# Latent attention: O^T transposed between the projections, O at the end of a step, one long exponential

### What does this kernel compute?

```python
d_qk = D_H + D_HR                      # 8 + 4, 16 heads
c_q = x @ W_DQ
Qc = (c_q @ W_UQ)...; Qr = rope(c_q @ W_QR)
c_kv = x @ W_DKV
Kc = (c_kv @ W_UK)...; Kr = rope(x @ W_KR) broadcast to the heads
V = (c_kv @ W_UV)...
scores = clip(einsum('bhqd,bhkd->bhqk', [Qc Qr], [Kc Kr]), -80, 80)
scores = where(causal, scores, -inf)
weights = softmax(scores / sqrt(d_qk))
attn = einsum('bhqk,bhkd->bhqd', weights, V)
x = x + attn @ W_O                     # the input of all this is layernorm(x)
```

### What was edited?

TensorE's four transposes of `OT` go from the start of the next step to the end of the same step, between the projection of the second and of the first sequence of a pair. VectorE's reciprocal and product for `O` go with them, behind the residual addition. The first batch's scores pass through one exponential of 2048 columns instead of two of 1024, and ScalarE takes the second batch's O^T between the two exponentials of the other batch.

```diff
 pe_mla:
-                pe.wait_ge(m["exp"].sem, m["exp"].at(4 * s + 2 * b))
+                pe.wait_ge(m["exp"].sem, m["exp"].at(3 * s + b))
...
             if soft is not None:
                 scores(0)
-            if outp is not None:
-                pe.wait_ge(m["OT"].sem, m["OT"].at(2 * outp + 2))
-                for c in range(4):
-                    mm = pe.transpose(B2[:, c * 128:(c + 1) * 128],
-                                      OT[:, c // 2, c % 2 * 128:(c % 2 + 1) * 128], id32[:])
-                mm.then_inc(m["OTt"].sem, 1)
...
                 pe.matmul(PB[:, 1, 0:MEND], xnT[:, 1, :], w_mla[:], start=True, stop=True)
+            if vals is not None:
+                pe.wait_ge(m["OT"].sem, m["OT"].at(2 * vals + 2))
+                for c in range(4):
+                    mm = pe.transpose(B2[:, c * 128:(c + 1) * 128],
+                                      OT[:, c // 2, c % 2 * 128:(c % 2 + 1) * 128], id32[:])
+                mm.then_inc(m["OTt"].sem, 1)
+            if proj is not None:
                 if split is not None:
                     pe.wait_ge(m["k2"].sem, m["k2"].at(split + 1))
                 pe.matmul(PB[:, 0, 0:MEND], xnT[:, 0, :], w_mla[:], start=True, stop=True
 act_mla:
-                for u in range(2):
-                    act.activation(PP[s % 2][:, b, 2 * u:2 * u + 2]...
+                for u in halves:
+                    h = slice(2 * u, 4 if b == 0 else 2 * u + 2)
+                    act.activation(PP[s % 2][:, b, h]...
...
-                exps(0)
+                exps(0, (0,))
...
-                exps(1)
+                exps(1, (0,))
             if vals is not None:
                 take(1)
+            if soft is not None:
+                exps(1, (1,))
 dve_mla:
-                v.wait_ge(m["exp"].sem, m["exp"].at(4 * s + i + 1))
+                v.wait_ge(m["exp"].sem, m["exp"].at(3 * s + max(i, 1)))
...
-            if outp is not None:
-                s = outp
-                (reciprocal and product for O, behind the statistics)
...
                 v.tensor_tensor(X[:, 2 * s:2 * s + 2, :], B3[:, 0:256]..., ALU.add).then_inc(m["took"].sem, 1)
+            if vals is not None:
+                s = vals
+                v.wait_ge(m["OTt"].sem, m["OTt"].at(s + 1))
+                v.wait_ge(m["O"].sem, m["O"].at(s))
+                ot = B2[:].rearrange("t (h r) -> t h r", r=16)
+                v.reciprocal(rden[:], ot[:, :, DH]).then_inc(m["rden"].sem, 1)
+                v.wait_ge(m["rden"].sem, m["rden"].at(s + 1))
+                v.wait_ge(m["xo_ps"].sem, m["xo_ps"].at(g + 3))
+                v.tensor_tensor(O[:]..., ot[:, :, 0:DH], rden[:]..., ALU.mult).then_inc(m["O"].sem, 1)
```

More of the change, by code:

```diff
@@ L293, in act_mla, with exps @@
             m = mla
-            def exps(b):
+            def exps(b, halves=(0, 1)):
                 s = soft
@@ L298, in exps @@
                 act.wait_ge(m["PV"].sem, m["PV"].at(2 * s - 2))
-                for u in range(2):
-                    act.activation(PP[s % 2][:, b, 2 * u:2 * u + 2].rearrange("k j g q -> k (j g q)"),
-                                   SS[:, 2 * u:2 * u + 2].rearrange("k j g q -> k (j g q)"),
+                for u in halves:
+                    h = slice(2 * u, 4 if b == 0 else 2 * u + 2)
+                    act.activation(PP[s % 2][:, b, h].rearrange("k j g q -> k (j g q)"),
+                                   SS[:, h].rearrange("k j g q -> k (j g q)"),
                                    ACT.Exp, scale=SCALE_MLA).then_inc(m["exp"].sem, 1)
@@ L420, in dve_mla @@
                                 X[:, 2 * s:2 * s + 2, :], ALU.add).then_inc(m["took"].sem, 1)
+            if vals is not None:
[6 more added lines that the diff above has]
+                v.wait_ge(m["xo_ps"].sem, m["xo_ps"].at(g + 3))
+                v.tensor_tensor(O[:].rearrange("t b (h d) -> t (b h) d", d=DH), ot[:, :, 0:DH],
+                                rden[:].unsqueeze(2).broadcast_to([128, 2 * H, DH]), ALU.mult
+                                ).then_inc(m["O"].sem, 1)
         def pool_mla(po, g, norm, proj, split, soft, vals, outp):
```

### Where does the old version spend its time?

One profiled execution on the slowest core, in us unless ns is written; L12 is line 12 of the kernel. 1 busy time (PEld: TensorE's weight loads), 2 busy tenths in 40 slices (PEclk: granted clock), 3 DMA queues, 4 the chain that ended last, 5 costly groups with the idle time before them and its releaser, 6 DMA issues.

```text
span 1420.3 us, 52077 instructions
## 1 busy us (share of the span) xinstructions
PE 1234.2 (87%) x19272; PEld 821.1 (58%) x19272; DVE 1200.0 (84%) x3130; ACT 991.2 (70%) x1912; POOL 800.6 (56%) x1252
## 2 busy tenths in 40 slices
PE   4889888884899999999999999986999969888897
PEld 2566666663677777777777777763455433333333
DVE  3899999984799999998888888881787779999999
ACT  2888888884688888888888888873445435555555
POOL 3788888852256666654444444444333236666666
PEclk9999999996799999999999999998999979999999
DMA  7200000000000000000000000000000000000000
GB/s 165 67 3 3 3 3 3 3 3 1 2 3 3 3 2 3 3 6 14 18 17 13 17 17 13 17 3 1 1 0 0 0 3 17 17 15 17 17 17 19
DMA packets 25697, 18.80 MB, mean 13 GB/s; under 512 B 3889, under 2 KB 22817, under 8 KB 25505
## 3 DMA queue, kind: packets, MB, share of 16 engines
q1 hardware_dynamic: 25504, 16.00, 4.3%
HBM read 11.80 MB, written 4.19 MB: 11 GB/s over the span
## 4 chain that ended last, share of the span: by engine, by line
PE 36%; DVE 23%; issue 21%; POOL 11%; ACT 6%; DVEq 1%; POOLq 1%; SPq 0%; ACTq 0%; DMA 0%
DVE V L1267 6%; PE B L225 5%; PE SS L966 4%; PE B L988 4%; DVE negm L729 3%; PE PB L567 3%; PE PB L254 2%; PE PB L286 2%; DVE V L1237 2%; ACT QKT L717 2%; PE B L549 2%; POOL r L867 2%; POOL rstdc L824 2%; PE PB L289 2%; PE B L278 2%
## 5 line engine op out<-in xcount | busy, mean ns | idle before, releaser
L729 DVE TENSOR_REDUCE negm<-SS 128x8 bf16<-128x1024 f32 (+1 forms) x256 | 302.1, 1180 | 39.1 <-PE SS L506 37.2
L859 POOL TENSOR_TENSOR r<-r,mvc 128x256 f32<-128x256 f32 x64 | 39.2, 613 | 209.2 <-DVE mvc L811 209.2
L514 PE MATMUL SS<-mT,sel 32*128 32x128 bf16 (+1 forms) x2048 | 151.6, 223 | 0.9 <-ACT T L648 0.9
L518 PE MATMUL SS<-QKT 32*128 32x128 f16 (+1 forms) x2048 | 144.2, 216 | 0.0
L1191 PE MATMUL SS<-w_e,P 128*128 128x512 f32 x256 | 121.5, 619 | 16.3 <-DVE V L1267 15.2
L1224 POOL TENSOR_TENSOR P<-P 128x512 f32<-128x512 f32 x64 | 82.1, 1283 | 86.1 <-ACT P L1208 86.1
L506 PE MATMUL SS<-QKT 32*128 32x128 f16 (+1 forms) x2048 | 101.9, 216 | 17.9 <-DVE negm L729 10.0
L518 PEld LDWEIGHTS SS<-QKT 32*128 32x128 f16 (+1 forms) x2048 | 110.1, 111 | 0.2
L514 PEld LDWEIGHTS SS<-mT,sel 32*128 32x128 bf16 (+1 forms) x2048 | 106.6, 110 | 2.0 <-ACT T L648 1.6
L506 PEld LDWEIGHTS SS<-QKT 32*128 32x128 f16 x2048 | 72.4, 93 | 46.6 <-DVE negm L729 30.1
L1191 PEld LDWEIGHTS SS<-w_e,P 128*128 128x128 f32 x256 | 47.4, 195 | 86.7 <-issue 49.8
(11 more groups left out here) (221 smaller groups left out, 3825.7 us busy)
## 6 DMA issues: line engine op xcount, KB each, us to landing
out_dram<-O SPq DMA_DIRECT2D x64, 64.0 KB, 1.5
cx<-in_ctx SPq DMA_DIRECT2D x32, 120.0 KB, 2.1
mask_rows<-in_mask_Bx1xS2x_bk SPq DMA_DIRECT2D x1, 960.0 KB, 12.3
w_f<-in_L_xattn_ffW SPq DMA_DIRECT2D x2, 256.0 KB, 3.4
X<-in_x SPq DMA_DIRECT2D x1, 256.0 KB, 2.9
gb<-in_L_xattn_g SPq DMA_DIRECT2D x3, 64.0 KB, 5.4
gb<-in_L_xattn_b SPq DMA_DIRECT2D x3, 64.0 KB, 6.1
id<-in_c_ident SPq DMA_DIRECT2D x1, 64.0 KB, 2.4
```

Of the source, the lines that this page charges most:

```text
L514: pe.matmul(SS[0:nkt, 2 + j % 2, h, :], sel[r, NG * bt + h, 0:nkt], mT[r, :], start=True, stop=False)
L518: mm = pe.matmul(SS[0:nkt, 2 + j % 2, h, :], QKT[r, p, bt, 1, h, 0:nkt], QKT[r, p, bt, 0, h, :], start=False, stop=True)
L729: v.tensor_reduce(negm[:, 2 * u:2 * u + 2, NG * b:NG * b + NG], SS[:, 0:2, :, 0:nk], AX, ALU.max, negate=True).then_inc(pa["max"].sem, 1)
```

### How long did it take before?

| | us |
|---|---|
| median of 3 runs | 1428.86 |
| the profiled execution | 1422.12 |
| its span | 1420.3 |
| busy in the span: PE, DVE, ACT, POOL | 1234.2, 1200.0, 991.2, 800.6 |
| busy from 100 to 200 us: PE, DVE, ACT, POOL | 89.19, 93.35, 82.57, 87.05 |

### Did it help?

The edit cost 2.6% of the run time.

The kernel after took 1464.29 us (median of 4 runs, 1463.04 to 1467.16) against 1428.96 us before; the ratio is 1.0259, with a 95% interval from 1.0230 to 1.0287. It is 35 us slower, where no change was forecast.

A forecast was written before the change was run, and what follows sets the result against it. A VectorE-ScalarE loop was taken to set the 9.22 us step; gains of 0.46 us against 0.42 (VectorE) and about 0.5 (TensorE) cancel within 0.1 us, so -2 to +1 us over 33 steps: 1427 us, range 1416 to 1438.

The forecast's parts named there:

- the low part comes 0.46 us earlier: Between rotary and low part on VectorE: reciprocal and O leave, so the low part starts at about 142.76 instead of 143.22.
- VectorE's wait for V: Ahead of VectorE's low part: it needs V, done at 142.72, so VectorE has to wait there anyhow.
- those 0.46 us: Per latent-attention step: the gain from the earlier low part, with 0.42 us paid back at the step's end.
- a loop through VectorE and ScalarE: Latent-attention step of 9.22 us: rotary, ScalarE's high part and V, low part, four clips, residual, next rotary set the pace.
- The tail: Step's end on VectorE: 0.36 + 0.42 us plus a hand-over, 0.82, where it idled 0.40; 0.42 paid back.
- 33 steps: Latent attention: about 33 steps at 9.22 us, expected 9.15 to 9.25 after, together -2 to +1 us.
- The long exponential: ScalarE: the longer exponential saves perhaps 0.1 us, but off the loop that sets the pace.
- The strongest way to slower: Step's end: transposes and O run serially, rotary 0.3 us later, 10 us in all, to 1439; slower by over 0.5%: 0.21.

### Why was the prediction wrong?

**The main cause: GpSimd's subtraction is caught behind VectorE's clip.** Taking O out of the front of the step lets VectorE reach the second batch's first clip 0.43 us earlier after the rotary (2.18 us instead of 2.61). GpSimd's second low-part subtraction, that of the rotary keys, has not moved (2.22 us after the rotary, before 2.21), so the clip now comes ahead of it, by 0.04 us (156.26 against 156.30). While the clip runs, the subtraction stands: 1.44 us instead of 0.40. TensorE's transposes of queries and keys need its result, and their wait for it came to 57.7 us over the phase, against 2.8 in two steps before; VectorE in turn waited 33.6 us for these transposes, against 3.3 in three steps before. With only a wait added that lets the subtraction go first, the kernel took 1428.88 us instead of 1464.29, and the last pair's rotary started at 317.6 us instead of 345.0 (before: 307.1). So 27.4 of the 37.9 us that this phase lost go with the collision. Some 5.4 of these come from five steps that took 11.43 to 11.48 us with a granted TensorE clock of 0.85; in the step ahead of the first of them TensorE had been busy for 8.21 of 10.37 us. From the fourth step on neither the kernel before nor the one with the wait has such a step; what brings the clock down was not tested. With the subtraction held into the clip in the kernel before, nothing else changed, that kernel took 1463.29 us in its one run, with two steps at the lower clock.

The Trainium skill, page "SBUF — State Buffer", section "Who interferes with whom", has this rule: a VectorE instruction with two inputs in SBUF contends with a GpSimd instruction that reads SBUF. By the section "SBUF: two separate sides" of the same page of the Trainium skill, whichever of the two starts first keeps the shared ports for its whole instruction. The clip reads the exponentials and the causal bounds, both in SBUF, and in the kernel before the trace agrees on the order in both directions: a copy that came 0.05 us ahead of the clip kept its 0.50 us and the clip grew from 1.22 to 1.53; a copy that came behind it grew from 0.50 to 1.50. In size the block was not quite full there: the copy ran 0.45 us into the clip, and the clip grew by 0.31. The runs show who waits for whom; that the ports are the reason is the rule's, as no run took the clip's second input away.

**The forecast that the low part comes 0.46 us earlier and that VectorE's wait for V then bounds it held.** It came 0.47 us earlier (1.57 against 2.04 us after the rotary), behind a wait of 0.33 for V.

**The step that failed was to book those 0.46 us as gained by the whole step.** The forecast took the pace from a loop through VectorE and ScalarE. GpSimd was not in it, and an instruction of GpSimd under the clip was put at nothing. So 9.15 to 9.25 us a step were forecast, and 10.37 came. In the trace of before the clip already took 1.53 us next to one copy and the next copy 1.50; that a GpSimd instruction triples under a clip could be read there. The right question was which instruction would be under the clip once it started 0.4 us earlier. It was the one that TensorE waits for. Nor is the gain there without the collision: with the subtraction let through first, the clip waits for it and starts 2.66 us after the rotary, before 2.61.

**The tail, reciprocal and O at the end of the step, was to cost 0.42 us; it cost 0.40 without the collision and 0.67 with it.** From the start of the residual addition to the next rotary the kernel before took 0.82 us, the kernel with the subtraction let through 1.22, and the kernel after 1.49, with 0.32 of waiting for TensorE's transposes of O^T. Up to its transposes of queries and keys, which start 3.80 us after the rotary instead of 3.08, a step of the kernel after lost 0.72 of the 1.15 us; the stretch behind them took 6.57 us (157.88 to 164.45) against 6.14 (144.26 to 150.40). The forecast counted 33 steps; the trace has 31 from the first rotary to the last, which changes none of its sums by 1 us.

**The long exponential was forecast to lie off the path, and it does.** One of 2048 columns took 1.90 us, two of 1024 took 1.96; with two again, and all else as after, the kernel took 1463.31 us.

**The strongest way to slower was named as the tail, 10 us.** It was the wrong mechanism for most of the loss. With the collision taken away 10.5 us were left by the last rotary (317.6 against 307.1), and 4.0 us in the medians (1428.88 against 1424.86). That 10 and 10.5 agree is in part luck: 0.40 us a step are the tail's, and they stay because the gain ahead of the clip did not come. The untouched rest of the program took 1113.2, 1116.2 and 1109.0 us in the profiled executions of the kernels before, after and with the wait; that covers the difference between 10.5 and 4.0, but what made it vary stays open.

### What carries over to other kernels?

In these traces the clip, a VectorE instruction with two operands in SBUF, and GpSimd's subtractions and copies in SBUF took turns, and the loser shows as busy for longer (1.44 us instead of 0.40), not as idle; look for an instruction whose duration has two values. Before a change that moves VectorE by some tenths of a microsecond, list which GpSimd instruction will lie under each long VectorE instruction afterwards, and who waits for it. Where the order matters, a wait that lets the short instruction go first can pay: here 0.39 us of waiting in a step took the kernel from 1464.29 to 1428.88 us. And a gain on one engine's chain is a gain of the step only if no other engine hands over later: here GpSimd's subtraction was over 2.61 us after the rotary before, and 2.62 with the wait.

### What did the runs show of the hardware that was not expected?

A lead of 0.03 to 0.04 us decided the turn. In 30 of the 32 steps of the kernel after the clip had this lead, and each time the subtraction took 1.43 to 1.45 us. In the kernel before the clip was ahead in one step alone, by 0.03 us, and there the subtraction took 1.44; where the subtraction was ahead, by 0.26 us or more, it took 0.40 or 0.41. The blocked instruction ended 0.25 to 0.26 us after the clip, less than the 0.40 us it takes alone, which suggests that some of its time passes while the clip still runs.

Being blocked isn't always paid for: GpSimd's centring of the next pair also grew, from 0.61 to 1.51 us under the next clip, but its normalised rows were ready at 164.37, before TensorE took them at 164.90.
